# Two transformer layers over 16 graphs, run as one stream of 32 graphs instead of two phases with a barrier between them

## The chip, the cores and the metric

One core of a Trainium2 chip runs the whole program, one launch. The metric is the device time in microseconds (us), as the median of the runs. A core has TensorE (PE, matmuls into the eight PSUM banks; its weight loads are shown as PEld), VectorE (DVE), ScalarE (ACT, which holds one set of function tables at a time), GpSimd (POOL) and SyncE (SP, which here issues every DMA). Each engine works through its own instructions strictly in order and is tied to the others by semaphores.

## The reference, cut to what matters

Sixteen graphs of 512 nodes with 256 features go through four layers. The first two are attention layers with 8 heads over the graph's adjacency matrix; the first has a feed-forward part behind it, with a gelu, and the second has none. The third and fourth layer are not touched by the change.

```
# layer 1 (b = 16, s = 512, d = 256, H = 8, HD = 32)
nx = _ln(x, ln1_g, ln1_b)
q, k, v = (nx @ wq + bq), (nx @ wk + bk), (nx @ wv + bv)      # 8 heads of 32
bias = where(adj > 0, 0.1 * adj * adj, -inf)
attn = softmax(einsum('bhqd,bhkd->bhqk', q, k) / sqrt(HD) + bias)
out = einsum('bhqk,bhkd->bhqd', attn, v)
x1 = x + (out @ wo + bo)
x = x1 + gelu(_ln(x1, ln2_g, ln2_b) @ w1 + b1) @ w2 + b2      # w1: 256 x 1024, w2: 1024 x 256
# layer 2
q, k, v = (x @ Wq + bq), (x @ Wk + bk), (x @ Wv + bv)
attn = softmax(where(adj == 0, -inf, einsum('bnhd,bmhd->bhnm', q, k) * scale))
h = einsum('bhnm,bmhd->bnhd', attn, v) @ Wo + bo
x = layer_norm(h + x, gamma, beta)
```

## The kernel before

`build` calls one phase for each layer. `encoder_phase` is called twice, with `ffn=True` for the first layer and with `ffn=False` for the second. Each call allocates its own buffers, runs a small block that loads the weights and splits each into a high and a low part (`load_encoder_weights`, L287 to L370), then one long block in which the 16 graphs are pipelined, and ends in `ph.clear()`, a barrier of all engines that resets the phase's semaphores.

Inside the long block the order of work is written out by hand: the tables `ORDERS_0` and `ORDERS_1` list, for each engine, the steps of one iteration, which comes round once per graph. A place in a table is `kind.number+late`. Every graph has three parts: `prep` (load, norm, the turned features, q, k and v), `heads` (32 attention tiles, one for each of 8 heads and 4 row blocks), and `tail` (projection, and in the first layer the feed-forward part). In an iteration the heads of one graph run beside the tail of the graph before and the prep of the graph after. `work(engine)` turns a table into the list of (kind, number, graph).

The kinds that the argument speaks of, with their lines:

- PE: `score` (L644, one matmul of a tile into one of 3 score banks), `turn` (L651, 4 transposes of the exponentiated tile into one of 2 turn banks), `mix` (L664, attention times value, for 4 tiles), `qk`, `v`, `project`, `up`, `down` (each a `product`, lines L233 to L235: three matmuls for a high and low split), `turna` and `turnb` (L633, transposes of the features for the prep and for the feed-forward part). `spread`, `project`, `turnb`, `up`, `down`, `turna`, `v` and `qk` share two PSUM banks in turn: `claim` waits until the unit before the last one has been read out of its bank.
- ACT: `exp` (L734), `copy` (L740, 20 of the 32 turned tiles; DVE copies the other 12 at L845), `gelu` (L785, reads an `up` out of its bank), `fhia` and `fhib` (L771, L777, read `turna` and `turnb`), `raw` (L745), `qhi`, `val`. Before an `exp` that follows a `gelu`, and before a `gelu` that follows an `exp`, the compiled program has an ACT_TABLE_LOAD, shown with the line of the function that needs it. The other kinds need none.
- DVE: `row` (L837, adds bias and takes the row's extreme), `copy`, `lo` (L890, the low part of a gelu's output), `floa`, `qlo`, `x1`, `sum` and others. POOL: `hi` (the high part of a gelu's output), `res`, `addb2`. SP: every load and store.

Two tiles' worth of lead or lag is about what the buffers allow between engines: 3 score banks, 4 probability tiles (`prob`), 2 turn banks, 2 shared banks.

## Time and profile before

| | |
|---|---|
| median of 3 runs | 3195.84 us (3195.83 to 3197.35) |
| the profiled execution | 3193.36 us, of which 3191.6 us are the span of the trace |
| TensorE busy, share of the span | 93% |
| TensorE weight loads busy | 80% |
| VectorE busy | 72% |
| ScalarE busy | 58% |
| GpSimd busy | 13% |
| mean granted TensorE clock | 0.972 |

The page's part 1 gives these shares. Part 2 cuts the span into 40 slices and is read for where the busy shares fall. Three phase changes stand out in TensorE's row: after the first layer, after the second, and after the third. The windows view gives the busy time of every engine in a stretch; the timeline gives start and length of each instruction and, in brackets, how long the engine had been idle before it and what released it. Consecutive instructions of an engine overlap by about 0.1 us, so a duration is not what an instruction adds to a full engine: that is the distance from its start to the start of the next.

### The profile page before, as it was taken

How to read it: one execution, taken by the hardware profiler on the slowest of the kernel's cores; microseconds unless marked ns; L12 is line 12 of the kernel's file. 1: busy time of each engine (PE TensorE's matmuls, PEld its weight loads, DVE VectorE, ACT ScalarE, POOL GpSimd, SP SyncE). 2: the span in 40 equal slices, each digit the busy share in tenths (PEclk: the TensorE clock that was granted, in tenths of full speed). 3: DMA queues.
4: the chain of work that ended last, by engine and by line, in shares of the span. 5: the costliest groups of instructions: out<-in, count | busy, mean ns of one | idle time of the engine just before them, and what ended most of it. 6: DMA issues, size and time to landing. Idle time of an engine off the chain costs nothing. (4 is left out here: it accounts for less than half of the span.)

```text
span 3191.6 us, 69061 instructions
## 1 busy us (share of the span) xinstructions
PE 2965.4 (93%) x25192; PEld 2555.6 (80%) x25192; DVE 2291.4 (72%) x5411; ACT 1864.0 (58%) x3955; POOL 408.8 (13%) x417
## 2 busy tenths in 40 slices
PE   4899999999999966999999995999968999999997
PEld 4788888888888865888888884888867888888886
DVE  3878888888888734999999995455545676676674
ACT  3777777777777725999999993333332222222221
POOL 0111112111112110000000000111110011011010
PEclk8999999999999987999999998999989999999998
DMA  4333444334443205555555541121131111110110
GB/s 124 98 87 99 121 109 104 87 87 109 118 110 98 67 16 129 134 129 138 127 130 137 133 121 55 59 79 59 59 108 49 54 47 34 54 51 29 54 34 14
DMA packets 196482, 275.39 MB, mean 86 GB/s; under 512 B 22992, under 2 KB 105552, under 8 KB 196176
## 3 DMA queue, kind: packets, MB, share of 16 engines
q1 hardware_dynamic: 196176, 271.29, 31.9%
q8 instruction: 194, 3.18, 0.4%
q14 instruction: 112, 0.92, 0.1%
HBM read 95.05 MB, written 41.94 MB: 43 GB/s over the span
## 5 line engine op out<-in xcount | busy, mean ns | idle before, releaser
L837 DVE CUSTOM_DVE_ANT_0 l_prob<-l_score_bank,l_bias 128x512 f32<-128x512 f32 x1024 | 688.0, 685 | 97.3 <-PE l_score_bank L644 48.6
L734 ACT ACTIVATE l_prob<-l_prob,l_low 128x512 f32<-128x512 f32 x1024 | 730.4, 718 | 41.4 <-DVE l_low L837 40.5
L651 PE MATMUL l_turn_bank<-l_ident,l_prob 128*128 128x128 f32 x4096 | 607.1, 275 | 17.3 <-ACT l_probT L740 7.6
L651 PEld LDWEIGHTS l_turn_bank<-l_ident,l_prob 128*128 128x128 f32 x4096 | 480.9, 141 | 115.4 <-issue 34.4
L644 PE MATMUL l_score_bank<-l_stack 128*128 128x512 f32 x1024 | 429.3, 452 | 24.7 <-DMA l_stack<-l_parts 21.3
L740 ACT ACTIVATE l_probT<-l_turn_bank 128x512 f32<-128x512 f32 x640 | 377.8, 593 | 91.9 <-PE l_turn_bank L651 89.1
L845 DVE COPY l_probT<-l_turn_bank 128x512 f32<-128x512 f32 x384 | 262.4, 683 | 51.9 <-PE l_turn_bank L651 49.4
L664 PE MATMUL l_mix_bank<-l_probT,l_value 128*32 128x128 f32 x8192 | 276.6, 276 | 0.0
L1351 PE MATMUL l_bank<-l_mapped_hi,l_mask 128*128 128x258 f32 x1024 | 239.9, 284 | 11.1 <-DVE l_mapped_lo L1445 6.4
L664 PEld LDWEIGHTS l_mix_bank<-l_probT,l_value 128*32 128x32 f32 x8192 | 208.1, 109 | 52.0 <-issue 46.0
L644 PEld LDWEIGHTS l_score_bank<-l_stack 128*128 128x128 f32 x1024 | 183.1, 191 | 55.7 <-DMA l_stack<-l_parts 24.6
L734 ACT ACTIVATION_READ_ACCUMULATOR l_prob<-l_prob,l_low 128x1 f32 x1024 | 198.4, 194 | 0.0
L1351 PEld LDWEIGHTS l_bank<-l_mapped_hi,l_mask 128*128 128x128 f32 x1024 | 180.5, 189 | 19.6 <-issue 17.5
L1350 PE MATMUL l_bank<-l_mapped_lo,l_mask 128*128 128x256 f32 x768 | 193.9, 281 | 0.0
L1406 ACT ACTIVATE l_mapped_hi<-l_bank 128x512 fp32r<-128x512 f32 x128 | 76.6, 598 | 176.8 <-PE l_bank L235 176.8
L233 PE MATMUL l_dense<-l_w2h,l_hidden 128*128 128x256 f32 x512 | 147.1, 287 | 4.6 <-issue 4.6
L235 PE MATMUL l_dense<-l_w2l,l_hidden 128*128 128x256 f32 x512 | 145.9, 285 | 0.0
L234 PE MATMUL l_dense<-l_w2h,l_hidden 128*128 128x256 f32 x512 | 145.8, 285 | 0.0
L1350 PEld LDWEIGHTS l_bank<-l_mapped_lo,l_mask 128*128 128x128 f32 x768 | 144.7, 188 | 0.0
L1445 DVE TENSOR_TENSOR l_mapped_lo<-l_bank,l_mapped_hi 128x512 fp32r<-128x512 f32 x128 | 85.1, 683 | 75.6 <-ACT l_mapped_hi L1406 75.1
L785 ACT ACTIVATE l_gelu<-l_dense,l_b 128x512 f32<-128x512 f32 x128 | 86.7, 689 | 80.6 <-PE l_dense L235 79.7
L614 POOL TENSOR_TENSOR l_xres<-l_x_sb,l_bo 128x1024 f32<-128x1024 f32 x32 | 76.6, 2395 | 415.9 <-DMA x<-l_xres 378.2
(286 smaller groups left out, 6952.4 us busy)
## 6 DMA issues: line engine op xcount, KB each, us to landing
l_stack<-l_parts SPq DMA_DIRECT2D x1024, 128.0 KB, 2.4
l_adj<-adj SPq DMA_DIRECT2D x32, 1024.0 KB, 6.5
l_x_sb<-x SPq DMA_DIRECT2D x50, 512.0 KB, 3.9
l_bias<-no_edge SPq DMA_DIRECT2D x34, 512.0 KB, 4.6
x<-l_xres SPq DMA_DIRECT2D x32, 512.0 KB, 2.9
no_edge<-l_edge SPq DMA_DIRECT2D x16, 512.0 KB, 7.7
x_t<-l_hid_t SPq DMA_DIRECT2D x16, 512.0 KB, 2.9
l_hid_in<-x_t SPq DMA_DIRECT2D x16, 512.0 KB, 7.2
```

The costliest lines, as they stand in the source:

```text
L233: pe.matmul(out, lh, rh, start=first, stop=False)
L234: pe.matmul(out, ll, rh, start=False, stop=False)
L235: return pe.matmul(out, lh, rl, start=False, stop=last)
L644: pe.matmul(score_bank[:, n % SCORES], stack[a][:, 0, h, q * P:(q + 1) * P], stack[a][:, 1, h], start=True, stop=True).then_inc(scores, 1)
L651: mm = pe.transpose(turn_bank[:, n % 2, b * P:(b + 1) * P], prob[:, n % 4, b * P:(b + 1) * P], ident[:])
L664: mm = pe.matmul(mix_bank[HD * h:HD * (h + 1), 0, q * P:(q + 1) * P], value[s][:, b, HD * (GH * a + h):HD * (GH * a + h + 1)], probT[:, qu ...
L734: act.activation(prob[:, n % 4], prob[:, n % 4], ACT.Exp, bias=low[s][:, column(i):column(i) + 1], scale=-1.0, accum_out=total[s][:, colum ...
L740: act.activation(probT[:, n // GH % 2, n % GH], turn_bank[:, n % 2], ACT.Copy)\
L837: dve.tensor_tensor_reduce(prob[:, n % 4], score_bank[:, n % SCORES], bias[s][:, q], -HEAD_SCALE, 3e38, ALU.add, ALU.min, low[s][:, column ...
L845: dve.tensor_copy(probT[:, n // GH % 2, n % GH], turn_bank[:, n % 2]).then_inc(copied_dve, 1)
L1350: pe.matmul(bank[s][:, m, 0:D], near, mapped_lo[s][:, b, d % 2], start=False, stop=False)
L1351: mm = pe.matmul(bank[s][:, m, 0:D + 2], near, mapped_hi[s][:, b, d % 2], start=b == 0, stop=b == NT - 1)
```

## The change

The two calls of `encoder_phase` become one, which runs 32 graphs: 0 to 15 are the first layer's, 16 to 31 the second layer's graphs 0 to 15. The barrier, the second weight block and the second set of buffers go away.

- `work(engine)` now gives the first layer's pattern for graphs 0 to 15, then a list written out place by place (`ORDERS_0_TO_1`, places are `kind.number@graph`), then the second layer's pattern for graphs 16 to 31. What stands in the list is left out of the two patterns. It runs on PE from the middle of graph 15's heads to the end of graph 18's.
- The second layer's four weights are loaded (`loadw`) into the adjacency buffer, which is free once graph 15's bias is made, and are split into high and low parts (`freshhi` on ACT, `freshlo` on DVE) that overwrite the first layer's wq, wk, wv and wo as soon as their last reader is done. Three row vectors (`loadrows`) go into the buffer of the stored edge mask. Three small vectors more are loaded at the start.
- `qk`, `v` and `project` of graph 16 wait for the split weights; `Steps.wait` counts a different number of steps per graph in the two layers; the second layer's edge mask is a half of the same buffer that held the first layer's bias.

```diff
 class Steps:
...
+    def __init__(self, sems, first, second, graphs):
...
     def wait(self, eng, g, n):
...
-        if 0 <= g < self.graphs:
-            eng.wait_ge(self.sems[g % STREAMS], self.per * (g // STREAMS) + n)
+        if 0 <= g < 2 * self.graphs:
+            before = self.first * (min(g, self.graphs) // STREAMS) + self.second * (max(g - self.graphs, 0) // STREAMS)
+            eng.wait_ge(self.sems[g % STREAMS], before + n)
...
+ORDERS_0_TO_1 = {
+    "act": """
+        copy.0@15 mixhi.1@14 val.0@15 exp.3@15 copy.1@15 exp.4@15 qhi.3@15 freshhi.0@16 freshhi.1@16 exp.5@15
...
+            between = turn_over[engine]
+            for place in halves(first, 0, graphs):
+                if place not in between:
+                    yield place
+            yield from between
+            for place in halves(second, graphs, 2 * graphs):
+                if place not in between:
+                    yield place
...
+             (w_next["bq"], bq_next[:]), (w_next["bk"], bk_next[:]), (w_next["bv"], bv_next[:])],
...
                     if k == "loadx":
...
+                        if g >= graphs:
+                            stored.wait(sp, g - graphs, 16)
...
+                    elif k == "loadw":
...
+                        bias_made.wait(sp, g - 1, NT + 1)
+                        no_edge_made.wait(sp, g - 1, 1)
+                        name_ = weight_names[i]
+                        sp.dma_start(fresh[name_], w_next[name_].rearrange("(t p) m -> p t m", p=P))\
+                            .then_inc(fresh_loaded[name_], 16)
...
+                    elif k == "freshhi":
...
+                        name_ = weight_names[i]
+                        act.wait_ge(fresh_loaded[name_], 16)
+                        if name_ == "wo":
+                            projected.wait(act, g - 1, 2)
+                        elif name_ == "wv":
+                            v_done.wait(act, g - 1, 2)
+                        else:
+                            qk_done.wait(act, g - 1, 2 * GROUPS)
+                        act.activation(split[name_][0][:], fresh[name_], ACT.Copy).then_inc(fresh_hi, 1)
...
                     elif k == "qk":
...
                         bank = claim(pe, k, i, g)
+                        if g == graphs:
+                            pe.wait_ge(fresh_lo, 2)
...
-    encoder_phase(nc, "l0", a["x"], adj, no_edge, x1, l0, graphs, patterns(ORDERS_0), True)
-    encoder_phase(nc, "l1", x1, None, no_edge, x2, l1 | {"ln_g": a["L1_gnn_gamma"], "ln_b": a["L1_gnn_beta"]}, graphs, patterns(ORDERS_1), False)
+    encoder_phase(nc, "l0", a["x"], adj, no_edge, x1, x2, l0, l1, graphs, patterns(ORDERS_0), by_graph(ORDERS_0_TO_1),
+                  patterns(ORDERS_1))
```

Two places show how the instructions move. The first is ScalarE around the gelus of graph 15, the first layer's last. Before the change, this is what stands from the last head copies of the first layer to the second layer's weights (L740 copy, L745 raw, L763 mixhi, L777 fhib, L785 gelu, L341 the weights' high parts):

```order
L740 ACTIVATE l_probT<-l_turn_bank 128x512 x2
L745 ACTIVATE l_raw<-l_mix_bank 128x512
L763 ACTIVATE l_hidden<-l_raw,l_bv 128x512 x2
L777 ACTIVATE l_feats<-l_dense 128x512 x2
L785 ACT_TABLE_LOAD
L785 ACTIVATE l_gelu<-l_dense,l_b 128x512 x8
L555 UNCONDITIONAL_BRANCH
L330 UNCONDITIONAL_BRANCH
L341 ACTIVATE l_wqh<-l_prob 128x512
L341 ACTIVATE l_wkh<-l_prob 128x512
L341 ACTIVATE l_wvh<-l_prob 128x512
L341 ACTIVATE l_woh<-l_prob 128x512
```

In the changed kernel the first three of those eight gelus (L952) stand among exps (L901) and copies (L907) of graph 16:

```order
L901 ACTIVATE l_prob,l_total<-l_prob,l_low 128x512 x2
L952 ACT_TABLE_LOAD
L952 ACTIVATE l_gelu<-l_dense,l_b 128x512
L901 ACT_TABLE_LOAD
L901 ACTIVATE l_prob,l_total<-l_prob,l_low 128x512
L952 ACT_TABLE_LOAD
L952 ACTIVATE l_gelu<-l_dense,l_b 128x512
L907 ACTIVATE l_probT<-l_turn_bank 128x512
L901 ACT_TABLE_LOAD
L901 ACTIVATE l_prob,l_total<-l_prob,l_low 128x512 x2
L952 ACT_TABLE_LOAD
L952 ACTIVATE l_gelu<-l_dense,l_b 128x512
```

The eight gelus stood together behind one table load; now exps stand between every two of them, with a load on each side. The five that follow go on in the same way, up to the eighth gelu and the load ahead of the next exp.

The second place is TensorE at the same point: the first `up` of graph 15 (six matmuls with w1). Before, it follows the projection and the transposes, and no tile of another graph stands near it:

```order
L234 MATMUL l_dense<-l_woh,l_hidden 128x256
L235 MATMUL l_dense<-l_wol,l_hidden 128x256
L633 MATMUL l_dense<-l_ident,l_norm 128x128 x8
L233 MATMUL l_dense<-l_feats,l_w1h 128x512
L234 MATMUL l_dense<-l_feats,l_w1l 128x512
L235 MATMUL l_dense<-l_feats,l_w1h 128x512
L233 MATMUL l_dense<-l_feats,l_w1h 128x512
```

After, scores (L805) and turns (L812) of graph 16 stand on both sides of each `up`:

```order
L805 MATMUL l_score_bank<-l_stack 128x512
L812 MATMUL l_turn_bank<-l_ident,l_prob 128x128 x4
L353 MATMUL l_dense<-l_feats,l_w1h 128x512
L354 MATMUL l_dense<-l_feats,l_w1l 128x512
L355 MATMUL l_dense<-l_feats,l_w1h 128x512
L353 MATMUL l_dense<-l_feats,l_w1h 128x512
L354 MATMUL l_dense<-l_feats,l_w1l 128x512
L355 MATMUL l_dense<-l_feats,l_w1h 128x512
L805 MATMUL l_score_bank<-l_stack 128x512
L812 MATMUL l_turn_bank<-l_ident,l_prob 128x128 x4
```

The second layer's tiles have moved up beside the first layer's feed-forward part; nothing else stands between them on this engine, neither barrier nor weight block.

## Rows read from the trace of the kernel before

**Rows 1.** Page, part 2: busy tenths of TensorE, 40 slices of 79.8 us.

```profile
PE   4899999999999966999999995999968999999997
```

**Rows 2.** Windows: stretch, length; busy (instructions) of each engine; clock; DMA share, GB/s.

```profile
139.00:1087.00 948.00, 946.64 (x9140) 825.93 (x9141) 785.73 (x1852) 735.75 (x1537) 172.72 (x194) 1.00 0.40 101
1320.00:1364.00 44.00, 44.00 (x512) 37.48 (x508) 40.63 (x106) 40.86 (x99) 3.62 (x3) 1.00 0.54 133
1141.00:1188.00 47.00, 32.79 (x184) 29.04 (x184) 17.23 (x32) 9.93 (x14) 9.24 (x11) 0.82 0.00 1
...
1209.00:1245.00 36.00, 24.76 (x135) 19.90 (x134) 11.79 (x28) 14.79 (x32) 4.45 (x2) 0.68 0.53 130
```

**Rows 3.** Timeline, PE: first score matmul of graphs 14, 15, 16, 18, 19. Start, length, line.

```profile
1001.33 0.48 PE L644 MATMUL l_score_bank<-l_stack 128*128 128x512 f32 x1
...
1069.11 0.48 PE L644 MATMUL l_score_bank<-l_stack 128*128 128x512 f32 x1
...
1231.29 1.22 PE L644 MATMUL l_score_bank<-l_stack 128*128 128x512 f32 x2 [9.04 <-DMA l_stack<-l_parts]
...
1318.51 0.48 PE L644 MATMUL l_score_bank<-l_stack 128*128 128x512 f32 x1
...
1362.50 0.48 PE L644 MATMUL l_score_bank<-l_stack 128*128 128x512 f32 x1
```

**Rows 4.** Timeline, PE: three of its waits between the layers, in brackets with releaser.

```profile
1153.09 1.97 PE L633 MATMUL l_dense<-l_ident,l_norm 128*128 128x128 f32 x8 [5.38 <-DVE l_norm L823]
...
1180.00 0.55 PE L233 MATMUL l_dense<-l_w2h,l_hidden 128*128 128x256 f32 x1 [4.58 <-issue]
...
1208.69 1.97 PE L633 MATMUL l_dense<-l_ident,l_x_sb 128*128 128x128 f32 x8 [20.87 <-DMA l_x_sb<-x]
```

**Rows 5.** Timeline, PE: turns, a score, a mix, and two first matmuls of an up.

```profile
1022.90 0.60 PE L651 MATMUL l_turn_bank<-l_ident,l_prob 128*128 128x128 f32 x4
...
1023.61 0.63 PE L651 MATMUL l_turn_bank<-l_ident,l_prob 128*128 128x128 f32 x4
1024.17 1.08 PE L664 MATMUL l_mix_bank<-l_probT,l_value 128*32 128x128 f32 x32
1025.18 0.66 PE L651 MATMUL l_turn_bank<-l_ident,l_prob 128*128 128x128 f32 x4
...
1161.08 0.39 PE L233 MATMUL l_dense<-l_feats,l_w1h 128*128 128x512 f32 x1
...
1162.48 0.39 PE L233 MATMUL l_dense<-l_feats,l_w1h 128*128 128x512 f32 x1
```

**Rows 6.** Timeline, ScalarE, graph 13's gelus beside graph 14's exps; last, graph 15's first gelu.

```profile
1032.35 1.26 ACT L785 ACTIVATE l_gelu<-l_dense,l_b 128x512 f32<-128x512 f32 x2
...
1042.77 0.69 ACT L785 ACTIVATE l_gelu<-l_dense,l_b 128x512 f32<-128x512 f32 x1 [0.23 <-PE l_dense L235]
1043.47 1.28 ACT L734 ACT_TABLE_LOAD   x1
1044.77 0.72 ACT L734 ACTIVATE l_prob<-l_prob,l_low 128x512 f32<-128x512 f32 x1
...
1045.49 0.71 ACT L734 ACTIVATE l_prob<-l_prob,l_low 128x512 f32<-128x512 f32 x1
...
1047.41 0.60 ACT L740 ACTIVATE l_probT<-l_turn_bank 128x512 f32<-128x512 f32 x1
1047.90 0.71 ACT L734 ACTIVATE l_prob<-l_prob,l_low 128x512 f32<-128x512 f32 x1
...
1159.45 0.69 ACT L785 ACTIVATE l_gelu<-l_dense,l_b 128x512 f32<-128x512 f32 x1 [2.46 <-PE l_dense L235]
```

**Rows 7.** Groups of instructions, ScalarE: table loads at the gelu line; busy, mean ns, idle before.

```profile
L785 ACT ACT_TABLE_LOAD x16 | 20.5, 1283 | 0.3
```

**Rows 8.** Timeline, SyncE's DMA queue at the start: the last two vectors, the first weight.

```profile
4.50 0.91 SPq L313 DMA_DIRECT2D l_b<-L_gnn_b  x2
5.45 0.44 SPq L315 DMA_DIRECT2D l_prob<-L_gnn_wq  x1
```

More of the change, by code:

```diff
@@ L84, in patterns, with by_graph @@
                 for i, _, late in (rest.partition("+"),)] for e, order in orders.items()}
+def by_graph(orders):
+    return {e: [(k, int(i), int(g)) for k, _, rest in (place.partition(".") for place in order.split())
+                for i, _, g in (rest.partition("@"),)] for e, order in orders.items()}
 ORDERS_0 = {
@@ L374 @@
 class Steps:
-    def __init__(self, sems, per, graphs):
-        self.sems, self.per, self.graphs = sems, per, graphs
+    def __init__(self, sems, first, second, graphs):
+        self.sems, self.first, self.second, self.graphs = sems, first, second, graphs
     def of(self, g):
@@ L383, in wait, with encoder_phase @@
     def wait(self, eng, g, n):
-        if 0 <= g < self.graphs:
-            eng.wait_ge(self.sems[g % STREAMS], self.per * (g // STREAMS) + n)
-def encoder_phase(nc, name, x_in, adj, no_edge, out, w, graphs, orders, ffn):
+        if 0 <= g < 2 * self.graphs:
+            before = self.first * (min(g, self.graphs) // STREAMS) + self.second * (max(g - self.graphs, 0) // STREAMS)
+            eng.wait_ge(self.sems[g % STREAMS], before + n)
+def encoder_phase(nc, name, x_in, adj, no_edge, mid, out, w, w_next, graphs, first, turn_over, second):
     with ExitStack() as ctx:
@@ L486, in work, with second_norm, vector, halves @@
+        vectors_loaded, fresh_hi, fresh_lo = (ph.sem(k) for k in ("rows_loaded", "fresh_hi", "fresh_lo"))
+        def second_norm(g):
+            return 1 if g < graphs else 0
+        def vector(pair, g):
+            return pair[0] if g < graphs else pair[1]
         def work(engine):
             own = {"heads": 0, "tail": -1, "prep": 1}
-            for k in range(-1, graphs + 3):
-                for kind, i, late in orders[engine]:
-                    g = k - late + own[part_of(kind)]
-                    if 0 <= g < graphs:
-                        yield kind, i, g
+            def halves(orders, low, high):
+                for k in range(low - 1, high + 3):
+                    for kind, i, late in orders[engine]:
+                        g = k - late + own[part_of(kind)]
+                        if low <= g < high:
+                            yield kind, i, g
+            between = turn_over[engine]
[6 more added lines that the diff above has]
+                    yield place
@@ L588, in _ @@
                         summed.wait(sp, g, 4)
-                        sp.dma_start(rows(out[g]), xres[g % STREAMS][:]).then_inc(stored.of(g), 16)
-                for g in range(graphs - STREAMS, graphs):
+                        sp.dma_start(rows(mid[g] if g < graphs else out[g - graphs]), xres[g % STREAMS][:]).then_inc(stored.of(g), 16)
+                for g in range(2 * graphs - STREAMS, 2 * graphs):
                     stored.wait(sp, g, 16)
-                    if ffn:
-                        no_edge_stored.wait(sp, g, 16)
             @block.gpsimd
@@ L689, in _ @@
                             x_loaded.wait(pe, g, 16)
-                        turn(g, (k, i), norm if ffn else x_sb, i).then_inc(turned_x.of(g), 1)
+                        turn(g, (k, i), norm if g < graphs else x_sb, i).then_inc(turned_x.of(g), 1)
                     elif k == "up":
@@ L713, in _ @@
                         bank = claim(pe, k, i, g)
+                        if g == graphs:
+                            pe.wait_ge(fresh_lo, 3)
                         for t in (2 * i, 2 * i + 1):
@@ L762, in _ @@
                             projected.wait(act, g - 1, 2)
-                        act.activation(mixT[:, 0, i], raw[:, i], ACT.Identity, bias=bv[:, i:i + 1])\
+                        act.activation(mixT[:, 0, i], raw[:, i], ACT.Identity, bias=vector((bv, bv_next), g)[:, i:i + 1])\
                             .then_inc(mix_hi.of(g), 1)
@@ L866, in _ @@
                         x1_made.wait(dve, g, 2)
-                        row_stats(g, xres[s], second)
-                    elif k == "norm2" and ffn:
-                        turned_x.wait(dve, g + 1, CT)
+                        row_stats(g, xres[s], second_norm(g))
+                    elif k == "norm2" and g < graphs:
+                        if g + 1 < graphs:
+                            turned_x.wait(dve, g + 1, CT)
                         turned_x.wait(dve, g - 1, 2 * CT)
```

248 lines of the change are left out of this document (187 added, 61 removed).

## The prediction

> **What bounds the kernel now.** I read the page's slices first: TensorE is at 9 tenths almost all through the first two layers, and its row drops to 6 in the two slices where the first layer gives way to the second [rows 1]. Two questions follow: what sets the pace on either side of that dip, and what is in it.
>
> The windows answer the first. In the first layer's regular part TensorE is busy for 946.6 of 948.0 us, DVE for 785.7, ACT for 735.8. In one period of the second layer TensorE is busy for all 44.0 us, and DVE (40.6) and ACT (40.9) are close behind [rows 2]. The timeline confirms that TensorE never waits there: from one graph's first score to the next one's are 1069.11 - 1001.33 = 67.78 us in the first layer and 1362.50 - 1318.51 = 43.99 us in the second [rows 3]. Both layers are bound by TensorE, so whatever TensorE idles is lost, and what it has to do stays.
>
> The dip is a pipeline that runs empty and fills again. After 1141 us only graph 15's tail is left, and TensorE is busy for 32.8 of 47 us, at a mean clock of 0.82; the refill from 1209 to 1245 has 24.8 of 36 us, at 0.68 [rows 2]. Single waits are the chain of norm (5.38 us), the second half of the feed-forward part (4.58), and then 20.87 us in which the last store lands, the barrier passes, weights are loaded and split and x arrives; the first score waits 9.04 us more for its operands [rows 3, 4].
>
> **The dip's price.** Take the stretch from the first score of graph 15 to that of graph 19 (1069.11 to 1362.50): 293.4 us [rows 3]. Counting the tables of both kernels, TensorE issues the same in it: four times what a second-layer graph needs, two feed-forward parts (2 `turnb`, 8 `up`, 4 `down` each), and two `qk` and one `v` more. A feed-forward part costs the difference of the periods, 67.78 - 43.99 = 23.8 us; a `qk` or `v` has as many columns as an `up`, 1.4 us [rows 5]. Together 4 x 43.99 + 2 x 23.8 + 3 x 1.4 = 227.8 us. The rest, 293.4 - 227.8 = 65.6 us, is what barrier, drain, refill and low clock cost. A stream that keeps TensorE full saves this, and no more. The weights' split (four of each on ACT and DVE) goes with the stream too, on engines that have room in graph 15's stretch, and is in neither sum.
>
> **What the stream puts in its place.** The row to look at is one that ends up on another engine. In the regular pattern the eight gelus stand together and cost two table loads a graph; over the first layer there are 16 loads at the gelu line, 1283 ns each [rows 7]. The list between the layers scatters them. Counted in the changed order, graph 14's gelus form four groups between exps (8 loads), graph 15's eight groups (16 loads): 24, where the kernel before has four (three at these gelus, one at the second layer's first exp). What one load adds to a full ACT: gelu to exp is 1044.77 - 1042.77 = 2.00 us with the load between, where a gelu followed by its like takes 0.57 to 0.60 (two take 1.26, of which the last 0.69); so 1.4 us [rows 6].
>
> *Graph 15's gelus.* TensorE's own work from the first `up` to `turna.1` of graph 17: 8 ups at 1.40, 8 pairs of a turn and a score at 0.71, two mixes at 1.01 and two `turna` (four transposes each, like a turn; 0.43, a little over half a pair, is my estimate) make 11.2 + 5.7 + 2.0 + 0.9 = 19.8 us [rows 5]. ACT in the same stretch, in order: copy.16, exp.18 and exp.19 (1.9 us) before the first gelu; then up to the last gelu 15 loads at 1.4 (21.0), nine exps at 0.71 (6.4), eight gelus at 0.60 (4.8), and six reads, four copies, `raw` and `fhia`, at 0.49 (2.9) [rows 6]: 37.0 us. TensorE cannot run ahead of it: `up.i` needs the bank that gelu i-2 empties, a turn needs its exp, and `turna.1` needs the bank of the last gelu. So it ends at 37.4 instead of 19.8: 17.6 us lost. Then `qk.0` of graph 17 follows on fhia.1, a read of 0.6 us on ACT like a copy, and floa.1, a pass of the same size on DVE, with only one turn to cover them: I take 1 us more. 18.6 us.
>
> *Graph 14's gelus.* TensorE's own work up to `turna.1` of graph 16 is 8 ups, four turns and two scores (2.1) and two `turna`: 14.2 us. The chain runs up.0, up.1, two turns, up.2 (5.0), gelu.2 (0.7), then six loads (8.4), three exps (2.1), five gelus (3.0), one copy (0.5), and `turna.1` (0.4): 20.1 us. 5.9 us lost.
>
> Both are small beside graph 16's whole stretch, in which DVE and ACT have some room; but TensorE has none there to give it back.
>
> The Trainium skill ("ScalarE: Activation LUTs", section "What ACT_TABLE_LOAD costs") speaks harder against this change: 1283 ns for the load and some 1380 ns for the drain ahead of it, 2.66 us a switch. The load's length agrees to the nanosecond; the drain does not show, since the load starts 0.01 us after the gelu ends [rows 6]. By the page's figure the sum would lose some 27 us of the gain more. Its rule to batch calls by table set (section "Table sets: the hidden batching unit") is what the list breaks.
>
> **Smaller terms.** Three more vector loads at the start are issued ahead of the weights, which everything there waits for: (5.45 - 4.50) / 2 = 0.48 us each, 1.4 us [rows 8]; 0 if something else is later, so 0 to 1.4, and I take 1.4. `freshhi.3` stands behind exp.9 of graph 16 and waits for `project.1` of graph 15, which is about three tiles ahead; the stretch of graph 18 holds only 40.8 us of TensorE work beside some 40 of DVE's; I bound the two at 0 and 6 us (a first fill of this kind cost the 1.5 to 5.4 us waits of [rows 4]) and take 2. SP blocks on the landing of graph 15's edge mask before it loads the row vectors, with graph 16's mask and graph 15's second stack loads queued behind: these are needed half a graph (34 us) later, so 0. The two table runs leave TensorE at 20 of 37 us busy. Whether its clock stays at 2.4 GHz there no row says: it is 1.00 where TensorE never waits, and 0.68 and 0.82 in stretches with waits of 5 us [rows 2, 4]. These waits are of 1 to 3 us, so I take 0, upper end 18 (rival 3).
>
> Sum: -65.6 + 18.6 + 5.9 + 1.4 + 2.0 = -37.7 us. On the profiled execution (3193.36, its span 3191.6) that gives 3155.7. The median shown lies 2.5 above it, so 3158.
>
> **Rivals.**
> 1. *The loads hide.* If ACT stands ahead of TensorE when the gelus come (in the drain graph 15's first gelu had its table and still waited 2.46 us for its operand [rows 6]), or if TensorE finds other work, the full dip comes back: 3195.8 - 65.6 + 1.4 + 1 = 3133. Against it: a load hides only where ACT waits, and here the count has it full from the second gelu on. 12%.
> 2. *A switch costs twice its load.* If ACT must come to rest ahead of each load and that takes as long as the load itself (1.28 us), the 21 loads on the two chains (15 and 6) add 27 us: 3185. Against it: the load that is shown starts at once [rows 6]. 6%. This is what the page's drain would do.
> 3. *TensorE's clock falls in the gelu stretch.* At 1.2 GHz its 19.8 us become 40, about as long as ACT's chain, and every `up` stands in that chain at 2.8 instead of 1.4 us; with the way back up, 8 to 18 us: 3166 to 3176. The pages name this too ("TensorE: Matmul & The Clock Gate", section "A second HAM failure mode: psum-queue depth-cycling": short idles between groups of matmuls can throttle the clock again and again). For it: 0.68 and 0.82 in the half-busy stretches [rows 2]; against it: those have waits of 5 us and more, these of 1 to 3. 9%.
> 4. *The other side: the second layer's rhythm is lost.* Graphs 19 to 31 follow the old pattern, but enter it out of the list. If loads on SP, one queue in order, come in late (loadx waits for `res`, that for the store two graphs back), each period stretches. From 37.7 / 13 = 2.9 us a graph on it eats the gain; at 4 us, 3158 + 52 = 3210. For it: DVE and ACT have only 3 us a period to spare. Against it: TensorE's order, buffers and waits are the same as before. 3%.
>
> **How the numbers follow.** My forecast has 70%, rivals 1 to 4 have 12, 6, 9 and 3. Time: 3158 us. Its own range, from the bounds of the small terms and 20% on the chains, is 3150 to 3168. For 8 in 10, I reach a little past half way to the first rival, 3143, and to the upper end of the third, 3177. 0.2% is 6.4 us, about what a measurement of this kernel tells from no change. Faster holds in the forecast and in rivals 1 to 3: 95%, with 2% for a mix that ends within 0.2% and 3% for slower.
>
> **What would show it.** Score to score from graph 19 on again 44.0 us, and up to graph 14 67.8. From graph 15's first score to graph 19's about 254 us, not 228. TensorE's waits in it lie in two places, near graph 14's and graph 15's gelus, with ACT as releaser; ACT has no idle time inside them, and 54 table loads in all. The clock stays at 1.00 across. Wrong would be: the stretch near 228 (rival 1), table loads further apart than 1.4 us from their neighbours (2), clock at 0.5 (3), or a period above 45 (4).

## The result, and the profile after

| kernel | median | lowest to highest | profiled execution, span | against before, 95% |
|---|---|---|---|---|
| before, in the same set | 3196.3 us | 3195.83 to 3197.35, 4 runs | 3193.36, 3191.6 | |
| changed | 3169.56 us | 3166.36 to 3175.19, 4 runs | 3175.19, 3173.4 | 0.9918 (0.9901 to 0.9935) |

The stream is 27 us faster by these medians (23 in a second set, below), 18.2 us by the spans of the two profiled executions; that of the changed kernel was the slowest of its runs, 5.6 us above their median. All times from a trace below are of such single executions. 3158 us was forecast, and 3143 to 3177 as the range: the time lies in the range, but six tenths of the way from the forecast to the range's upper end. So the questions are: why is the stretch between the layers not as short as forecast, and is what shortened it what the prediction says?

The page's slices first (TensorE's busy tenths and its granted clock, 40 slices of 79.3 us):

```profile
PE   4899999999999998999999995999969999999997
...
PEclk8999999999999998999999997999989999999998
```

The two 6s of before have become a 9 and an 8 [rows 1]. The clock is at 8 in the same slice. The timeline gives the length of each graph: first score matmul of graphs 14 to 19, TensorE.

```profile
998.56 0.48 PE L805 MATMUL l_score_bank<-l_stack 128*128 128x512 f32 x1
...
1066.08 0.48 PE L805 MATMUL l_score_bank<-l_stack 128*128 128x512 f32 x1
...
1147.69 0.48 PE L805 MATMUL l_score_bank<-l_stack 128*128 128x512 f32 x1
...
1237.22 0.50 PE L805 MATMUL l_score_bank<-l_stack 128*128 128x512 f32 x1 [0.58 <-DMA l_stack<-l_parts]
...
1297.58 0.50 PE L805 MATMUL l_score_bank<-l_stack 128*128 128x512 f32 x1
...
1339.20 0.48 PE L805 MATMUL l_score_bank<-l_stack 128*128 128x512 f32 x1
```

From graph 15 to graph 19 it is 273.1 us, where it was 293.4 [rows 3] and some 254 were forecast. The spans differ by -18.2 us, made up like this: up to graph 15's first score -3.0 (1069.11 against 1066.08), this stretch -20.3, the rest of the second layer +0.8, and the two later layers, which the change doesn't touch, +4.4. Of the last, 2.7 us lie between the last score and the next layer's first transposes of x (44.4 against 41.7 us; 44.0 in the control below, phases_tanh, in which nothing is moved) and 2.2 in TensorE's part of the fourth layer (783.2 against 781.0; 781.1 to 783.4 in other runs), with 0.5 the other way in the rest: differences between single executions.

Outside the stretch TensorE hardly waits. The windows (stretch, its length, busy of PE, PEld, DVE, ACT, POOL with their instructions, clock, DMA share and GB/s) show the regular part of each layer, and below them the end of graph 15's gelus:

```profile
139.00:1087.00 948.00, 947.86 (x9228) 829.53 (x9227) 790.30 (x1873) 740.23 (x1544) 175.34 (x198) 1.00 0.41 104
1339.20:1383.50 44.30, 44.10 (x507) 37.44 (x506) 40.79 (x106) 41.03 (x100) 3.04 (x4) 1.00 0.52 132
...
1190.00:1212.00 22.00, 12.88 (x72) 9.46 (x75) 5.30 (x13) 21.72 (x30) 1.24 (x2) 0.84 0.00 1
1212.00:1222.00 10.00, 6.78 (x30) 5.07 (x21) 2.71 (x4) 4.78 (x8) 0.00 (x0) 0.51 0.00 0
```

From 1190 to 1212 us ScalarE is busy for 21.7 of 22 us, TensorE for 12.9. Graph 15's gelus on ScalarE, from the first load of the chain, and its end:

```profile
1179.71 1.28 ACT L952 ACT_TABLE_LOAD   x1
1181.01 0.69 ACT L952 ACTIVATE l_gelu<-l_dense,l_b 128x512 f32<-128x512 f32 x1
1181.71 1.28 ACT L901 ACT_TABLE_LOAD   x1
1183.01 0.72 ACT L901 ACTIVATE l_prob<-l_prob,l_low 128x512 f32<-128x512 f32 x1
1183.64 0.18 ACT L901 ACTIVATION_READ_ACCUMULATOR l_prob<-l_prob,l_low 128x1 f32 x1
1183.84 1.28 ACT L952 ACT_TABLE_LOAD   x1
...
1212.94 1.28 ACT L952 ACT_TABLE_LOAD   x1
1214.24 0.69 ACT L952 ACTIVATE l_gelu<-l_dense,l_b 128x512 f32<-128x512 f32 x1
```

No bracket stands at any row of this chain from 1179.71 to 1214.93: each instruction starts when the one ahead of it ends, for 35 us. TensorE stands behind it, with gelus and copies as its releasers:

```profile
1191.29 0.77 PE L353 MATMUL l_dense<-l_feats,l_w1h 128*128 128x512 f32 x1 [1.90 <-ACT l_gelu L952]
...
1196.39 0.63 PE L812 MATMUL l_turn_bank<-l_ident,l_prob 128*128 128x128 f32 x4 [1.78 <-ACT l_probT L907]
...
1201.72 0.76 PE L353 MATMUL l_dense<-l_feats,l_w1h 128*128 128x512 f32 x1 [2.63 <-ACT l_gelu L952]
...
1210.46 0.63 PE L794 MATMUL l_dense<-l_ident,l_x_sb 128*128 128x128 f32 x4 [2.98 <-ACT l_gelu L952]
...
1215.07 1.09 PE L794 MATMUL l_dense<-l_ident,l_x_sb 128*128 128x128 f32 x4 [2.61 <-ACT l_gelu L952]
```

The groups of instructions count the table loads, the 54 of the forecast (26 at each of these lines and 2 elsewhere), of the same length as before [rows 7]:

```profile
L952 ACT ACT_TABLE_LOAD x26 | 33.4, 1283 | 0.5
...
L901 ACT ACT_TABLE_LOAD x26 | 33.4, 1283 | 0.5
```

**Where TensorE's time went.** I gave each kind of step its mean distance to the next step in the regular parts (turn 0.41, score 0.30, mix 1.02, up 1.41, down 2.90, turna 0.43, turnb 0.40, qk 1.43, v 1.45, project 1.50, spread 0.41 us), summed them over a piece of TensorE's list, and took the sum from the time that the piece had. The rest is what the piece lost, whatever the reason; a value is good to some 0.3 us. The steps of the whole stretch come to 227.4 us (with the means before rounding), where the prediction had 227.8. A piece runs from the step of the row above to the start of the step that is named. The experiments stand beside the changed kernel:

| piece of TensorE's list | changed | stream_tanh | group15 | group14_15 | project_early | v_early |
|---|---|---|---|---|---|---|
| graph 15's first score to graph 14's first up | 0.9 | 0.9 | 1.8 | 1.3 | 0.8 | 1.3 |
| to turna.1 of graph 16 (graph 14's gelus) | 6.9 | -0.3 | 6.4 | 0.1 | 0.1 | 0.1 |
| to graph 16's first score | 1.6 | 0.0 | 0.0 | 1.2 | 1.2 | 1.2 |
| to graph 15's first up | 4.3 | 4.3 | 4.9 | 4.9 | 4.8 | 4.8 |
| to turna.1 of graph 17 (graph 15's gelus) | 18.6 | 0.3 | 2.1 | 2.1 | 2.1 | 2.1 |
| to graph 17's first score | 6.3 | 3.8 | 6.9 | 6.2 | 5.6 | 6.6 |
| to graph 18's first score | 6.3 | 6.3 | 5.9 | 5.9 | 5.9 | 7.3 |
| to graph 19's first score | 0.9 | 1.4 | 1.6 | 1.1 | 1.6 | 1.2 |
| lost in all, us | 45.8 | 16.7 | 29.6 | 22.8 | 22.1 | 24.6 |
| the stretch, us | 273.1 | 244.1 | 257.0 | 250.3 | 249.6 | 252.0 |

Two of the pieces are the prediction's chains. The other six lose 20.3 us in the changed kernel; the prediction had 3.0 for them (2.0, and 1 for a `qk`).

### The profile page after: what moved, and what is told of

It reads as the page before. It is cut to its first block and busy times, and to the rows that moved or that the text cites. A ratio compares the mean times of both kernels' runs of the same rounds, so it can differ in the third digit from the quotient of the medians.

```text
span 3173.4 us, 69120 instructions
## 1 busy us (share of the span) xinstructions
PE 2970.0 (94%) x25192; PEld 2556.7 (81%) x25192; DVE 2288.2 (72%) x5411; ACT 1892.3 (60%) x3975; POOL 408.5 (13%) x414
## 5 line engine op out<-in xcount | busy, mean ns | idle before, releaser
L901 ACT ACTIVATE l_prob<-l_prob,l_low 128x512 f32<-128x512 f32 x1024 | 730.8, 718 | 54.3 <-DVE l_low L1016 53.1
L812 PE MATMUL l_turn_bank<-l_ident,l_prob 128*128 128x128 f32 x4096 | 608.0, 276 | 18.6 <-ACT l_probT L907 7.0
L812 PEld LDWEIGHTS l_turn_bank<-l_ident,l_prob 128*128 128x128 f32 x4096 | 481.5, 141 | 118.0 <-issue 35.0
L805 PE MATMUL l_score_bank<-l_stack 128*128 128x512 f32 x1024 | 430.8, 453 | 16.9 <-DMA l_stack<-l_parts 12.3
L907 ACT ACTIVATE l_probT<-l_turn_bank 128x512 f32<-128x512 f32 x640 | 377.1, 593 | 92.2 <-PE l_turn_bank L812 89.1
L805 PEld LDWEIGHTS l_score_bank<-l_stack 128*128 128x128 f32 x1024 | 183.6, 191 | 47.8 <-issue 21.7
L901 ACT ACTIVATION_READ_ACCUMULATOR l_prob<-l_prob,l_low 128x1 f32 x1024 | 198.2, 194 | 0.0
L1537 PEld LDWEIGHTS l_bank<-l_mapped_hi,l_mask 128*128 128x128 f32 x1024 | 180.5, 189 | 19.6 <-issue 17.6
L1308 ACT ACTIVATE l_prob<-l_prob,l_low 128x512 f32<-128x512 f32 x64 | 46.3, 723 | 141.4 <-DVE l_low L1348 141.4
L787 POOL CAST l_hidden<-l_gelu 128x512 fp32r<-128x512 f32 x128 | 84.5, 686 | 349.7 <-PE l_dense L355 286.4
```

Of the source, the lines that this page charges most:

```text
L805: pe.matmul(score_bank[:, n % SCORES], stack[a][:, 0, h, q * P:(q + 1) * P], stack[a][:, 1, h], start=True, stop=True).then_inc(scores, 1)
L812: mm = pe.transpose(turn_bank[:, n % 2, b * P:(b + 1) * P], prob[:, n % 4, b * P:(b + 1) * P], ident[:])
L901: act.activation(prob[:, n % 4], prob[:, n % 4], ACT.Exp, bias=low[s][:, column(i):column(i) + 1], scale=-1.0, accum_out=total[s][:, colum ...
L907: act.activation(probT[:, n // GH % 2, n % GH], turn_bank[:, n % 2], ACT.Copy)\
L1537: mm = pe.matmul(bank[s][:, m, 0:D + 2], near, mapped_hi[s][:, b, d % 2], start=b == 0, stop=b == NT - 1)
```

## Experiments

Two theories stood at the start. The first: the loss is the table loads, as forecast, and a remainder. The second: it is the waits of the hand-written list, on data and buffers, and the loads lie beside them.

**Without switches, in the stream and in the phases (stream_tanh, phases_tanh).** Tanh stands in for Gelu at the same place (the feed-forward part then computes tanh). The Trainium skill ("ScalarE: Activation LUTs", section "Table sets: the hidden batching unit") lists tanh in exp's own set; the trace agrees: no table load is left at the gelu's or the exp's line.

```diff
-                        act.activation(gelu[:, i % 4], bank_of("up", i, g), ACT.Gelu, bias=b1[:, i:i + 1])\
+                        act.activation(gelu[:, i % 4], bank_of("up", i, g), ACT.Tanh, bias=b1[:, i:i + 1])\
```

> The changed kernel with Tanh in the gelu's place, which shares a table with exp: the same instructions of the same length, but 2 table loads in the program instead of 54. The feed-forward part computes another function. Theory A (the table loads and what they drag along, low clock and late neighbours, are nearly the whole 46 us that TensorE loses between the first scores of graphs 15 and 19): the stretch shrinks from 273 to 235 to 240 us, the time to 3132 to 3140. Theory B (the loads cost only their two chains, some 25 us; the other 20 us are waits of the list itself): stretch 247 to 250, time 3143 to 3149. Rival C (the loads hide, the list is at fault): stretch above 262, time above 3158.

> The kernel before, with Tanh in the gelu's place; the feed-forward part computes another function. Control: 32 loads fewer. A and B: they lie where ACT waits for TensorE, which never waits in the regular pattern, so 3192 to 3196 us, and periods of 67.8 and 44.0. If instead every load costs its 1.4 us, 3150.

Measured: the stream 3145.92 us (3143.73 to 3147.89), 0.9841 of before (0.9823 to 0.9859): the time of theory B, with a stretch of 244.1 us between the two theories' ranges. The phases 3198.6 us, 1.0006 (0.9996 to 1.0016), 2.6 us above the range, but no faster than the kernel before (3197.07 us in this set), as A and B had it. In stream_tanh the stretch, from its two first scores, and the window over it:

```profile
1063.06 0.48 PE L805 MATMUL l_score_bank<-l_stack 128*128 128x512 f32 x1
...
1307.17 0.47 PE L805 MATMUL l_score_bank<-l_stack 128*128 128x512 f32 x1
```

```profile
1063.10:1307.20 244.10, 232.10 (x2347) 196.77 (x2345) 181.67 (x446) 183.93 (x412) 31.88 (x31) 1.00 0.43 109
```

In the phases 32 loads cost nothing that could be measured: TensorE is full and ScalarE has the room. In the stream the same kind of load costs 29.0 us of the stretch (273.1 to 244.1): 25.5 in the two gelu pieces, whose loss is gone to within 0.3 us, and 3.5 in the others. The clock is 1.00 throughout the stretch. So in these kernels a load is dear where ScalarE is full and TensorE stands behind it, and free where ScalarE has room. And 16.7 us are lost without any load: the second theory holds for that part.

**The gelus in groups (group15, group14_15).** The same list, in which graph 15's gelus, and then also graph 14's, stand together; TensorE's ups, the first `down` of the graph and VectorE's `lo` steps move along. On ScalarE, graph 15 (cut):

```diff
-        copy.16@16 exp.18@16 exp.19@16 gelu.0@15 exp.20@16 gelu.1@15 copy.18@16 exp.21@16 exp.22@16 gelu.2@15
-        raw.0@16 exp.23@16 gelu.3@15 copy.20@16 copy.21@16 exp.24@16 exp.25@16 gelu.4@15 exp.26@16 gelu.5@15
+        exp.18@16 exp.19@16 gelu.0@15 gelu.1@15 copy.16@16 gelu.2@15 gelu.3@15 gelu.4@15 gelu.5@15 copy.18@16
+        gelu.6@15 gelu.7@15 exp.20@16 exp.21@16 raw.0@16 exp.22@16 exp.23@16 fhia.0@17 fhia.1@17 copy.20@16
```

> The changed kernel with graph 15's eight gelus together on ACT, the eight ups nearly together on TensorE, and down.0 of graph 15 moved up to cover the switch back; 40 loads. Theory A: from the first up of graph 15 to turna.1 of graph 17 plus what follows, 18.6 us and some 8 us of low clock and late neighbours return: 3142 to 3147. Theory B: 15 to 18 us return: 3151 to 3155. Rival C (the new order starves the heads as long as the loads did): 3163 to 3172.

> Both graph 14's and graph 15's gelus together, 34 loads as in the kernel before. Theory A: 3134 to 3142. Theory B: 3144 to 3149. Rival C: above 3158. From group15 to this, A and B both give 5 to 7 us.

> group14_15 once more, unchanged, as the reference for norm_spread in one set of runs: 3151 to 3155, and the same losses by piece as in its first trace (0.1, 4.9, 6.2, 5.9 us).

Measured: group15 3158.98 us (3156.28 to 3160.61), 0.9879 (0.986 to 0.9898), 40 loads: in none of the three ranges, 4 us above B's. By the traces the stretch is 16.1 us shorter, the 15 to 18 of B; by the medians it is 10.6 us. group14_15 3151.98 us (3151.36 to 3153.76), 0.9859 (0.9841 to 0.9877), 34 loads, again in no range, 3 us above B's; the step of 7.0 us from group15 is as expected. Once more, 3152.22 us (3151.2 to 3158.23), 0.9856, inside its range. group14_15's loads at the gelu's line, and the window over the stretch:

```profile
L948 ACT ACT_TABLE_LOAD x16 | 20.5, 1283 | 0.3
```

```profile
1068.80:1319.10 250.30, 234.77 (x2348) 198.39 (x2346) 182.30 (x446) 189.27 (x416) 32.24 (x31) 0.99 0.42 106
```

14 loads fewer take the loss at graph 15's gelus from 18.6 to 2.1 us, 6 fewer the one at graph 14's from 6.4 to 0.1. By itself this edit moves other steps too; but stream_tanh, which keeps the scattered order and has no loads, loses as little in the two pieces, so it is the loads and not the order around them. It is also the fastest of the kernels here that compute the same result: 44 us below the kernel before, 18 to 22 below the changed one.

**A stream without overlap (no_overlap).** The first layer's pattern runs to its end, then the second's begins, in one stream without barrier. Only the loads and three weight splits stand early:

```diff
-        score.5@15 turn.1@15 score.6@15 score.7@15 turn.2@15 qk.3@15 score.8@15 turn.3@15 project.0@14 turn.4@15
...
-        score.31@18
+        down.3@15
```

(TensorE's list is empty but for the first pattern's last step. The lists of ScalarE and VectorE hold the end of the first pattern with the new steps in it, and two waits ahead of `fhia` and `fhib` are fitted to the new order.)

> One stream without barrier, but without overlap of the layers: first the first layer's pattern to its end, then the second layer's. Only the loads (weights, x, mask) and three of the four weight splits stand early, beside graph 15's heads. It splits the 65.6 us of the dip. The 20.9 us that TensorE idles at the barrier and the 9.0 us before its first score are what the loads and the barrier cost; the rest is the drain of graph 15's tail and the refill by graph 16. Theory A, the barrier and the loads are worth about 12 to 22 us by themselves and overlap the rest: 3175 to 3184. Theory B, what is hidden behind the barrier comes back as a longer refill (x1 of the first graph, norm and split are a chain all the same): 3190 or more.

Measured: 3175.33 us (3171.83 to 3185.05), 0.9934 (0.9921 to 0.9948), theory A, at the lower end of its range. TensorE, timeline: first scores of graphs 15, 16 and 19, and its waits between them:

```profile
1065.16 0.48 PE L722 MATMUL l_score_bank<-l_stack 128*128 128x512 f32 x1
...
1150.01 1.97 PE L711 MATMUL l_dense<-l_ident,l_norm 128*128 128x128 f32 x8 [5.97 <-DVE l_norm L920]
...
1178.75 0.55 PE L270 MATMUL l_dense<-l_w2h,l_hidden 128*128 128x256 f32 x1 [6.73 <-issue]
...
1188.08 0.63 PE L711 MATMUL l_dense<-l_ident,l_x_sb 128*128 128x128 f32 x4 [0.44 <-DVE l_xres L997]
...
1208.45 0.80 PE L722 MATMUL l_score_bank<-l_stack 128*128 128x512 f32 x1 [8.93 <-DMA l_stack<-l_parts]
...
1339.83 0.48 PE L722 MATMUL l_score_bank<-l_stack 128*128 128x512 f32 x1
```

The stretch has 274.7 us. Against the rows of before [rows 3, 4], three waits are still there (5.97 for 5.38, 6.73 for 4.58, 8.93 for 9.04), and the fourth, at the barrier, has gone from 20.87 to 0.44 us. This is the finding that I had not looked for: the barrier and the loads that stood behind it (weights, x and mask, which here start early) are worth 18.7 us together, and the changed kernel, which overlaps the layers as well, has 273.1 us, 1.6 less (medians in one set: 3175.33 and 3174.44 us). How the 18.7 us divide between barrier and early loads, no run separates. Set beside the first experiment: the overlap by itself is worth 274.7 - 244.1 = 30.6 us, and the table loads that it brings cost 29.0 of them. (no_overlap was not run with Tanh; in the phases Tanh shortens the same stretch by 1.0 us, 293.4 to 292.4, so the 30.6 may be up to 1 us too high.)

**What the waits are that remain (project_early, v_early, norm_spread, norm_less).** group14_15 still loses 22.8 us, of which 4.9 before graph 15's first up and 6.2 after its gelus. ScalarE waited 1.15 us and VectorE 1.95 us there for `project.1` of graph 15; TensorE waits 2.31 us for a copy. project_early moves that step up; v_early then moves a `v` in front of the other wait:

```diff
-        project.0@15 score.9@16 score.10@16 turn.5@16 score.11@16 mix.0@16 project.1@15
+        project.0@15 project.1@15 score.9@16 score.10@16 turn.5@16 score.11@16 mix.0@16
...
-        turn.24@16 score.28@16 turn.25@16 score.29@16 v.0@17 turn.26@16
+        v.0@17 turn.24@16 score.28@16 turn.25@16 score.29@16 turn.26@16
```

> The grouped order of group14_15, with one step moved: project.1 of graph 15 stands right behind project.0 of graph 15 on TensorE (it stood three tiles later), so that the split of wo (freshhi.3), x1.1 and what follows on VectorE find it done. Between the first score of graph 16 and the first up of graph 15 group14_15 loses 4.9 us against TensorE's regular content of 25. Theory A, the loss is the wait on this step (ScalarE waited 1.1 us there, VectorE 1.9): the piece's loss falls to 2 to 3 us and the median by 2 to 3 us, to 3149. Theory B, VectorE's own work (26 us in the piece, against TensorE's 25) sets the pace there: the waits go, but something else in the piece takes their place, its loss stays at 4 to 5 us and the median within 1 us of 3152.

> The same as project_early, and v.0 of graph 17 moved on TensorE from behind score.29 of graph 16 to before turn.24 of graph 16. In group14_15 TensorE waits 2.3 us there for ScalarE to read a turn bank and its granted clock falls for 3.4 us; from turna.1 of graph 17 to the first score of graph 17 it loses 6.2 us. Theory A, the wait is a matter of the order (TensorE runs out of work that does not need ScalarE): the v, 1.45 us, fills it, the low clock goes, and the median falls 2 to 4 us below project_early, to 3146 to 3149. Theory B, ScalarE's eight grouped gelus and two table loads hold up TensorE by a fixed amount: the wait moves behind the v and the median stays within 1 us of project_early.

Measured: 3154.07 us (0.9866, 0.9852 to 0.988) and 3153.68 us (0.9865, 0.9851 to 0.9879), no better than group14_15, and theory B both times, though project_early is 2 us above group14_15 where B had 1. ScalarE's wait is gone in project_early, but in the table the piece before graph 15's first up stays at 4.8, and the one before graph 17's first score goes from 5.6 to 6.6 in v_early. In v_early the wait before graph 17's first score, on its stacks' DMA, is the one that has grown; in group14_15 the wait stood at a turn:

```profile
1213.87 0.50 PE L801 MATMUL l_score_bank<-l_stack 128*128 128x512 f32 x1 [2.98 <-DMA l_stack<-l_parts]
```

```profile
1204.21 0.95 PE L808 MATMUL l_turn_bank<-l_ident,l_prob 128*128 128x128 f32 x4 [2.31 <-ACT l_probT L903]
```

Both times a wait went and another came in its place. The next two ask whether VectorE sets the pace in the piece before graph 15's first up. norm_spread issues its statistics and norm a block at a time between the rows; norm_less gives these steps 16 of 256 columns (it leaves the others out, so its result differs; shown for the statistics):

```diff
-        row.11@16 freshlo.3@16 stats2.0@15 row.12@16 copy.9@16 row.13@16 row.14@16 norm2.0@15 row.15@16
+        stats2.0@15 copy.7@16 stats2.1@15 row.11@16 stats2.2@15 freshlo.3@16 stats2.3@15 row.12@16 copy.9@16 row.13@16 norm2.0@15 row.14@16 norm2.1@15 row.15@16
```

```diff
-                        dve.bn_stats(stat[s][:, t], src[:, t]).then_inc(stats_done.of(g), 1)
+                        part = src[:, t, 0:16] if g == graphs - 1 and n else src[:, t]
+                        dve.bn_stats(stat[s][:, t], part).then_inc(stats_done.of(g), 1)
```

> group14_15 with two bunches of VectorE cut into pieces: graph 15's row statistics (1.8 us in one go) and its norm (1.4 us in one go) are issued a block at a time, one between every two row or copy steps of graph 16. Nothing else moves. It asks what the 4.9 us are that group14_15 loses between graph 16's first score and graph 15's first up. Theory A, the bunches: while VectorE is in one it empties no score bank, and TensorE waits 0.75 us behind each; in pieces they hide, the piece's loss falls by 1.5 to 3 us and the median by as much. Theory B, the sum of work: VectorE has 24 to 26 us to do there against TensorE's 24.4, with operands that come just in time, and cutting it up changes nothing: loss 4.5 to 5 us, median within 1 us of group14_15.

> group14_15 with less for VectorE to do: graph 15's second row statistics and its norm work on 16 of 256 columns (the other columns are left out), in the same eight instructions and places, which takes some 2.2 us of VectorE's 24.2 us out of the piece between graph 16's first score and graph 15's first up. Cutting these bunches up (norm_spread) changed nothing. Theory B, the sum of VectorE's work: the piece's loss falls from 4.9 to about 2.7 us, the median by 2 us to 3150. Theory C, no engine's sum but the distance between steps that depend on each other on three engines (score, row, exp, turn, copy, mix), which this order leaves shorter than the chain takes: the loss stays at 4 to 5 us and the median within 1 us of group14_15. Theory A of the run before, VectorE being held in one long bunch, would show as in B; norm_spread excluded it.

Measured: norm_spread 3152.32 us (3150.35 to 3169.43; 0.9863, 0.9838 to 0.9888), the piece lost 5.8 us; group14_15 beside it 3152.22 and 4.9. So it isn't the bunches. norm_less 3148.97 us (3143.56 to 3151.41; 0.9845, 0.9831 to 0.9858), the piece lost 3.9 us, between the 2.7 of one theory and the 4 to 5 of the other. But the edit took less work out than expected: the four statistics have 0.4 us in place of 1.4 and the four norms 0.9 in place of 1.4, so 1.5 us and not 2.2. 1.0 us of these 1.5 came back, which speaks for VectorE's work as a good part of this piece's loss; the rest of its stretch (252.5 us in all) was no shorter, in an execution that was the slowest of its runs. In group14_15_again, norm_spread and norm_less, in this order, TensorE's longest wait in the piece:

```profile
1161.93 0.50 PE L801 MATMUL l_score_bank<-l_stack 128*128 128x512 f32 x1 [0.89 <-DVE l_low L1012]
```

```profile
1161.45 0.51 PE L801 MATMUL l_score_bank<-l_stack 128*128 128x512 f32 x1 [1.17 <-DVE l_low L1012]
```

```profile
1166.87 0.47 PE L349 MATMUL l_dense<-l_feats,l_w1h 128*128 128x512 f32 x1 [0.61 <-issue]
```

The wait on a score bank does go with the work (none above 0.25 us is left there in norm_less), and the one at the first up, 0.88 us in group14_15_again, is then the longest with 0.61. VectorE's and ScalarE's busy time in that piece is 24.2 and 23.2 of 29.3 us: neither is full. What stays open is which chain of small distances makes up the rest; none of four edits found one cause.

One wait of the list has a cause that its rows name, and no run here moves it. In the changed kernel it is the longest outside the gelu pieces, 1.77 us, and it stands in every kernel that overlaps the layers, stream_tanh too, just before graph 18's first score. TensorE's last `mix` of graph 17 needs the last turned tile copied; on ScalarE `wide.0` of graph 17 (L920, one pass of 1.05 us over the reciprocal row sums) is ahead of that copy, and TensorE's list puts nothing between the last turn and the `mix`. ScalarE, then TensorE, in the changed kernel:

```profile
1294.89 1.05 ACT L920 ACTIVATE l_gelu<-l_total 128x1024 f32<-128x1024 f32 x1
1295.84 0.59 ACT L907 ACTIVATE l_probT<-l_turn_bank 128x512 f32<-128x512 f32 x1
```

```profile
1296.57 1.08 PE L825 MATMUL l_mix_bank<-l_probT,l_value 128*32 128x128 f32 x32 [1.77 <-ACT l_probT L907]
```

**The changed kernel again (stream_again).**

> The changed kernel once more, unchanged. Its first four runs lay between 3166 and 3175, wider than other kernels here. If its time is set by the order alone, the median is again 3166 to 3172 and the stretch from graph 15's first score to graph 19's is 273 us; if the granted clock inside the gelu stretch decides, that stretch and the sum of low clock in it (24 us in the first trace) vary together between the two traces.

Measured: 3174.44 us (3167.7 to 3176.12), 0.9921 (0.9908 to 0.9933), 2 us above the range expected for the median; the stretch 273.5 us as expected, its gelu pieces 6.9 and 18.6 us as before, to the tenth. The clock was low for 20.5 us in this stretch, 23.9 in the first trace, and the stretch is no shorter for it. Both profiled executions have 3173.4 us as their span and lie at the slow end of their runs, so what makes other executions up to 9 us faster stands in no trace. Single periods of the two layers do vary (69.03 where 67.5 is the rule, 45.4 for 44.0). Both sets give the same ratio to the kernel before.

## Why the prediction was right, and where not

- **What bounds it, and the dip's price: right.** TensorE issues 227.4 us of work in the stretch in every kernel here, whatever the order; only the loss changed. stream_tanh comes within 16.7 us of that floor.
- **Graph 15's gelus, 17.6 us and 1 for the `qk`: right.** From the first up to the start of `turna.1` of graph 17 it took 38.0 us, 37.0 were counted (37.4 with `turna.1` itself); 18.6 us were lost in it, where 17.6 were forecast. The gelu chain runs without idle time, as expected. The 1 us for `qk.0` is there as well (0.61 us of idle time, then low clock), in the next piece.
- **Graph 14's gelus, 5.9 us: right** to 1.0 us: 20.8 us to the start of `turna.1`, where 19.7 were counted (20.1 with it), 6.9 us lost.
- **Three vector loads, 1.4 us: not seen.** They are issued as counted, the first weight 1.43 us later, but the first score stands at 54.22 us where it stood at 54.16. It stands at 52.8 to 54.4 us in the other traces of streams and at 53.2 in phases_tanh, so a term of 1.4 us can be neither shown nor excluded there. The rows of SyncE's queue and of that score:

```profile
6.41 0.43 SPq L433 DMA_DIRECT2D l_bv_next<-L_gnn_bv  x1
6.88 0.43 SPq L435 DMA_DIRECT2D l_prob<-L_gnn_wq  x1
```

```profile
54.22 0.80 PE L805 MATMUL l_score_bank<-l_stack 128*128 128x512 f32 x1 [6.07 <-DMA l_stack<-l_parts]
```

- **Small waits of the list, 2.0 us: the term that failed.** The sentence "I bound the two at 0 and 6 us [...] and take 2" looked at two places, and it took its bound from waits of 1.5 to 5.4 us, of which [rows 4] shows only the upper end. The pieces outside the two chains lose 20.3 us, against 3.0 forecast in all; some 3.5 of these go with the loads (low clock and what queues behind them), 16.7 are there without a single load. Of these 16.7, some 12 us are waits, of which three have 1.0 to 1.8 us (the largest is the 1.77 us above) and the others less than 1; the rest are distances a little longer than the regular ones. For instance, in the changed kernel:

```profile
1169.62 0.49 PE L805 MATMUL l_score_bank<-l_stack 128*128 128x512 f32 x1 [0.89 <-DVE l_low L1016]
...
1235.56 1.08 PE L825 MATMUL l_mix_bank<-l_probT,l_value 128*32 128x128 f32 x32 [0.83 <-ACT l_probT L907]
...
1273.74 0.63 PE L812 MATMUL l_turn_bank<-l_ident,l_prob 128*128 128x128 f32 x4 [0.93 <-DVE l_probT L1024]
```

  What misled the count: it compared engines by their sums over a whole graph, where VectorE and ScalarE have room. The steady patterns show that such sums can be met to the tenth of a microsecond; this list, which runs once, doesn't meet them.
- **Rival 3, the clock: true in kind, not in price.** The granted clock fell to its lower level, 1.2 GHz, in five places (3.4 us each, the last 10.2 us); 1212 to 1222 us has 0.51. Each fall lies inside a wait of TensorE of 1.9 to 3.0 us or within 1.2 us behind one; the two gelu chains have six such waits, and stream_tanh, whose stretch has no fall, has none (its longest is 1.77 us). The price was to be 8 to 18 us. At graph 15's chain it was 1.0 us at most (38.0 against the 37.0 counted), since ScalarE is busy without a gap there and TensorE waits in any case; behind the chain, with the `qk`'s wait in it, 2.5 us (6.3 lost against 3.8 in stream_tanh). The prediction's argument against this rival, that the clock had fallen only beside waits of 5 us and more, was already untrue in the trace of the kernel before: there it fell half a microsecond behind a wait of 1.92 us, and the window from there has 0.50. (A wait of 2.59 us at 1144.60 had no fall in the 5 us behind it: the length of one wait does not tell it.)

```profile
1125.59 0.63 PE L651 MATMUL l_turn_bank<-l_ident,l_prob 128*128 128x128 f32 x4 [1.92 <-DVE l_probT L845]
```

```profile
1126.20:1129.40 3.20, 3.20 (x17) 3.20 (x16) 1.68 (x5) 1.89 (x5) 0.00 (x0) 0.50 0.00 0
```

- **Rival 2, a switch at twice its load: fallen.** Exp, load and gelu follow each other within 0.02 us, and gelu to exp is again 2.00 us with a load between (1181.01 to 1183.01), 1.4 us more than without. All 52 loads taken out gave 29.0 us; put down to the 21 on the two chains alone, that is 1.38 us each. By the 2.66 us that the Trainium skill ("ScalarE: Activation LUTs", section "What ACT_TABLE_LOAD costs") gives for each switch the 21 would cost 56 us; the measurement decides.
- **Rivals 1 and 4: not so.** The loads don't hide (the stretch has 273.1 us, not 228), and the periods from graph 19 on are 44.0 to 45.2 us, the same as before to 0.8 us over twelve graphs.
- **Unforeseen.** The first layer's period is 67.53 us instead of 67.78 [rows 3]. It is 67.5 in every kernel built as a stream, no_overlap included, and 67.78 in phases_tanh; 15 times 0.25 us are 3.8 us, and cover the 3.0 by which the stretch starts earlier. The order there is the same, and why it is shorter stays open.

Summed, by the traces: the forecast of -37.7 us had -39.1 for the stretch, and -20.3 came of it. Of the 18.8 us that are missing, 17.3 are the pieces outside the chains (20.3 against 3.0), 1.0 each the two chains, less 0.4 for the content, 227.4 instead of 227.8. The median is 11.6 us above the forecast, and that it lies inside the range is in part luck: the range's upper end was set for rival 3, the clock, and it was the small waits that used this room; and the 3.0 us of the shorter first layer, which the forecast didn't have, came on top (without them the median would be some 3173 us, still inside, and the traced execution outside).

## What to carry to other kernels

Before two stages are made to overlap, take out the barrier and start the next stage's loads early, without any overlap, and time that: here it was nearly the whole gain, and the overlap earned its 30.6 us only to pay 29.0 of them back in table switches. A list between two steady patterns should keep calls of one function set together, since a switch that is free beside a full TensorE is paid in full where ScalarE is the one that is waited for. And where a list runs only once, expect small losses along all of it (here 16.7 us on 227 us of work, 7%, in five of eight pieces, over and above the chains that can be counted), not only at the places that look tight.

## What the runs showed of the hardware that I had not expected

- A table load of 1283 ns adds 1.4 us to a full ScalarE and nothing more (gelu to exp 2.00 us, 0.57 to 0.60 without a load): the load starts 0.02 us after the instruction ahead of it ends.
- The granted clock fell at single waits of 1.9 to 3.0 us, also where TensorE had been busy for 14.1 of the last 16 us, the wait of 1.92 us included (1110 to 1126 us in the kernel before); I had taken waits of 5 us and more to be needed.
- Single periods of an otherwise regular pattern take 1 to 1.5 us more in some executions (69.03 us in stream_again where the same kernel's first trace has 67.53). Whether this is what makes the runs of a kernel differ, no trace shows.
